# Zero matmuls on TensorE in the first waits of an eight-core decoder kernel

**Profile.** How to read it: one execution, slowest core, us unless ns; L and a number is a source line. 1 busy time by engine, 2 the same in 40 slices (tenths; PEclk the granted TensorE clock), 3 DMA queues, 4 the chain that set the end, 5 groups by cost and what they waited for, 6 DMA issues and landing times.

```text
span 439.8 us, 7244 instructions; the slowest of 8 cores (431.7 to 439.8 us)
## 1 busy us (share of the span) xinstructions
PE 385.5 (88%) x2851; PEld 275.4 (63%) x2851; DVE 277.7 (63%) x577; ACT 200.7 (46%) x432; POOL 114.4 (26%) x127
## 2 busy tenths in 40 slices
PE   2899989978889999978998998869899987899994
PEld 1467878545566668954355787757445545568883
DVE  5599997767777736876978899773022358333403
ACT  2576422286666616227902990135878506222100
POOL 3480010067867653200003023235100013010000
PEclk9999999999999999999999999899999999988887
DMA  7670034000000000000020000002400098000000
GB/s 201 205 241 0 0 109 132 1 1 1 2 1 9 1 1 3 0 29 1 1 72 12 14 1 0 0 1 39 102 1 3 26 264 261 1 1 0 0 1 24
DMA packets 17963, 19.43 MB, mean 44 GB/s; under 512 B 6402, under 2 KB 15277, under 8 KB 17930
## 3 DMA queue, kind: packets, MB, share of 16 engines
q1 hardware_dynamic: 16042, 16.34, 12.9%
q10 hardware_dynamic: 1888, 2.63, 2.1%
HBM read 18.71 MB, written 0.26 MB: 43 GB/s over the span
## 4 chain that ended last, share of the span: by engine, by line
PE 41%; DVE 24%; issue 15%; ACT 10%; POOL 6%; DMA 2%; SPq 0%; POOLq 0%; DVEq 0%; ACTq 0%
PE PS L415 24%; DVE R L1900 4%; PE PS L915 4%; ACT R L1567 3%; DVE R L1914 3%; POOL R L1255 3%; PE PS L634 3%; ACT R L1452 2%; DMA R<-in_xT_dram 2%; DVE nm L1798 2%; DVE st L1631 2%; PE PS L618 2%; PE PS L594 2%; POOL XT L1272 1%; DVE XT L1681 1%
## 5 line engine op out<-in xcount | busy, mean ns | idle before, releaser
L1210 POOL TENSOR_TENSOR rstd<-ve,nhalf 128x2 f32<-128x2 f32 (+1 forms) x20 | 15.3, 767 | 191.3 <-DVE ve L1638 182.8
L1452 ACT ACTIVATE R<-PS,nm 128x256 f32<-128x256 f32 x80 | 36.7, 473 | 27.2 <-DVE nm L1798 25.7
L1255 POOL TENSOR_TENSOR R<-R,rs 128x1024 f32<-128x1024 f32 x20 | 37.6, 1892 | 33.9 <-DVE rs L1805 33.9
L415 PE MATMUL PS<-R 128*128 128x256 f32 (+1 forms) x168 | 44.0, 420 | 2.1 <-ACT R L1467 0.7
L415 PEld LDWEIGHTS PS<-R 128*128 128x128 f32 x168 | 33.9, 205 | 10.8 <-issue 1.8
L1798 DVE TENSOR_REDUCE nm<-PS 128x4 f32<-128x1024 f32 x20 | 24.4, 1225 | 16.5 <-PE PS L594 9.3
L1567 ACT ACTIVATE R<-PS 128x1024 f32<-128x1024 f32 x32 | 31.0, 1021 | 7.1 <-PE PS L915 7.0
L1815 DVE COPY R<-PS 128x512 f32<-128x512 f32 x40 | 27.3, 687 | 10.2 <-PE PS L618 10.1
L634 PE MATMUL PS<-R 128*64 128x128 f32 x320 | 26.3, 285 | 3.2 <-DVE R L1815 3.1
L618 PE MATMUL PS<-ident,R 128*128 128x128 f32 x160 | 25.8, 285 | 3.6 <-POOL R L1255 3.6
L425 PE MATMUL PS<-zeros 128*128 128x512 bf16 x111 | 27.5, 383 | 0.0
(11 more groups left out here) (272 smaller groups left out, 818.8 us busy)
## 6 DMA issues: line engine op xcount, KB each, us to landing
R<-in_K_rwkv_dram SPq DMA_DIRECT2D x2, 1024.0 KB, 12.1
R<-in_V_rwkv_dram SPq DMA_DIRECT2D x2, 1024.0 KB, 16.6
R<-in_wqkv_l_dram SPq DMA_DIRECT2D x3, 512.0 KB, 11.3
R<-in_fside_dram SPq DMA_DIRECT2D x2, 616.0 KB, 8.4
X<-in_x_dram SPq DMA_DIRECT2D x4, 256.0 KB, 4.9
R<-in_xT_dram SPq DMA_DIRECT2D x1, 1024.0 KB, 9.5
R<-in_w_fcT_dram SPq DMA_DIRECT2D x1, 1024.0 KB, 9.5
R<-in_w_projT_dram SPq DMA_DIRECT2D x1, 1024.0 KB, 11.9
```

The costliest lines, as they stand in the source:

```text
L415: ins = mm(dst, lhsT, rhs, start=(first and i == 0), stop=(last and i == len(pairs) - 1))
L1255: pool.tensor_tensor(E[:, i % 2, h:h + 4], E[:, i % 2, h:h + 4], rs[:, i % 2, h:h + 4].unsqueeze(2).to_broadcast([P, 4, KEYS]), ALU.mult). ...
L1452: ins = act.activation(E[:, i % 2, x], s[:, e, j], ACT.Exp, bias=nm[:, i % 2, x:x + 1], accum_out=sm[:, i % 2, x:x + 1])
```

**Starting point.**

| | us |
|---|---|
| median of three runs | 437.84 |
| the three runs | 437.84, 437.66, 455.7 |
| the profiled execution, its own time | 441.69 |
| its span, slowest core (core 2) | 439.8 |
| spans of cores 0 to 3 (granted clock) | 436.4 (0.983), 435.2 (0.983), 439.8 (0.972), 439.6 (0.972) |
| spans of cores 4 to 7 (granted clock) | 435.7 (0.983), 431.7 (0.994), 432.8 (0.993), 435.1 (0.987) |
| TensorE busy on core 2 | 385.5 (88% of the span) |
| VectorE, ScalarE, GpSimd busy on core 2 | 277.7, 200.7, 114.4 |

**Task.**

```python
def route(rt, num):
    scores = jnp.einsum('bnd,d->bn', x, rt)
    idx = jnp.argsort(scores, axis=-1)
    ...
xl = (x - mu) / jnp.sqrt(var + 1e-05) * ln_g + ln_b
q, k, v = jnp.split(xl @ wqkv_l, 3, -1)      # 1024 x 256 by 256 x 1536
...                                          # local attention over windows of 64
sq, iq = route(rt_q, NQ)                     # 256 queries and 256 keys picked
skv, ikv = route(rt_kv, NKV)
...                                          # full attention among them, added at their places
x = _layernorm(x + _L0_attn_ref(x, ...), axis=-1)
... # cross attention, feed-forward, and the second layer's three sub-layers
```

**Change tried.** Units 0 and 1 get 11 and 3 zero matmuls ahead of their wait, and 6 more stand ahead of the waits for the routing vectors and the transposed tokens. The zeros are written by GpSimd as the fifth constant instead of as the nineteenth, and the counts that the engines wait for are raised by one where that moves them. Nothing that is computed changes.

```diff
-FIRST_CONSTS = 4
-MASK_CONSTS = 6
+FIRST_CONSTS = 5
+MASK_CONSTS = 7
 CONSTS = 19
...
-            turn(0, XN, A)
-            turn(1, XN, A)
+            turn(0, XN, A, spins=11)
+            turn(1, XN, A, spins=3)
+            spin(6, V.banks[0])
             pe.wait_ge(rtb_ready, 1)
             pe.wait_ge(ld_xT, 16)
             routes(0)
...
             seq(pool.memset(nhalf[:], -0.5))
             seq(pool.memset(ident[:], 0.0))
             sel(ident[:], ALU.not_equal, 1.0, 0, [[-1, P]], 1)
+            seq(pool.memset(zeros[:], 0.0))
             assert steps[0] == FIRST_CONSTS
...
             seq(pool.memset(vpad0[:], 0.0))
             seq(pool.memset(unseen[:], NEG))
-            seq(pool.memset(zeros[:], 0.0))
             assert steps[0] == CONSTS, steps[0]
```

**Outcome.** New time over old: 1.0284, so slower.

| | before | after |
|---|---|---|
| median, us | 438.25 | 450.29 |
| single runs, us | 437.84, 437.66, 455.7, 438.67 | 448.46, 449.77, 450.89, 450.82 |
| ratio | | 1.0284, 95% interval 1.0253 to 1.0315 |
| profiled execution, its time and longest span | 441.69, 439.8 | 448.46, 446.7 |

The change made the kernel 2.8% slower. In the profiled execution the loss sits on cores 0 to 3 alone; in three other executions it sits on all eight, and in a fifth on all but cores 2 and 3.

The account below looks back on a forecast made before the run. The prediction took TensorE as the path from 20.44 us, after early waits for data. Starting the projection 1.7 us sooner gave 437.84 - 1.7 = 436.1 us, range 434.4 to 438.4.

Parts of the forecast that it names:

- The clock would be up before the scores: Before the first route scores: zero matmuls raise TensorE's clock by 12.47 us, saving up to 2.7 us of 6.30.
- The projection would start at about 18.7 us instead of 20.44: Projection start: 1.7 us sooner, limited by the first weight split ending at 18.61 and ScalarE's score copies.
- What the projection gains reaches the end: From 20.44 us TensorE is the path, unbroken to 59.95, so the 1.7 us gained at the projection's start reaches the end.
- The memset costs nothing: At the start: the added memset delays only TensorE's start, by 0.52 us, in which it has no work.
- The sum 437.84 - 1.7 = 436.1: Whole kernel: the time before less the projection's 1.7 us earlier start gives the forecast 436.1 us.
- The rival: Last eighth of the core: clock fall comes sooner or on more cores, losing 2 to 3 us; no separate chance.

Follow-up runs that it names:

- the change on the second chip: The change unaltered, run again on another chip beside the kernel before: 18 of 20 pairs fallen, median 452.59 us, ratio 1.0323.

**Why the prediction was wrong.**

The main cause of the outcome: the change makes TensorE's granted clock fall to 0.81 of full speed, in pairs of cores, 3.7 to 5.3 us after the first route scores begin at full clock, and it stays there for about 160 us (16.8 to 177 us on core 0). With the change 35 of 40 pairs of cores had a mean clock under 0.96 in ten executions on two occasions, against 14 of 156 for the kernel before. One fallen pair is enough, since the slowest core is the time: 450.29 us against 438.25, where 436.1 was forecast.

- **The clock would be up before the scores: right on seven of eight cores.** The eight matmuls took 3.67 us, where they took 6.30 before, most of them at the lower clock. On core 4 the clock was back at 0.50 during most of the scores, and they took 5.37 us.
- **The projection would start at about 18.7 us instead of 20.44, held there by the weights' split and the copies of the scores: right on the whole, with the gain sized too large from one core.** It started at 18.56 on core 0, with GpSimd's splits back to back from 16.09 and ScalarE's two copies from 15.92 to 16.98. The median of the eight cores went from 20.2 to 18.8, which is 1.4 us and not 1.7; single cores went from 2.2 us sooner (core 6) to 0.8 later (core 4).
- **What the projection gains reaches the end: right where the clock held.** Core 6, whose clock stayed up, ran its stretch of 102 projection matmuls from 33.63 us where it had begun at 35.86 before, in 24.06 us both times, and ended at 430.6 us against 432.8, 2.2 us sooner at both places. With zeros multiplied in place of the first scores, the executions without a fall were 0.25% faster than the kernel before, about 1.1 us, so the forecast gain was there, but smaller than 1.7.
- **The memset costs nothing: right.** The change without its zero matmuls took 437.80 us beside 437.81, ratio 1.0008.
- **The sum 437.84 - 1.7 = 436.1: here the prediction failed.** It took every other duration as unchanged, so that it held only if the granted clock stayed up. On core 0 the same 102 matmuls took 27.01 us instead of 24.06, and the core ended at 446.7 us against 436.4 before, though its projection started 1.4 us sooner (18.56 against 19.99). The loss alone is about 10.3 + 1.4 = 11.7 us, an estimate from that core's two traces.
- **The rival named the fall, with the wrong price and the wrong chance.** It said that added activity could bring the fall of the clock forward or to more cores, and put 2 to 3 us on it, from the 4 us by which the cores without a late fall were shorter. But that late fall began at about 388 us and was cut off after about 49 us, as the program ended. How long a whole one lasts was not to be seen there. It is 160 us, costs about 12, and came in each of the five executions, at least on two pairs, where the forecast gave a loss of over 2% a chance of 2 in 100.
- **A number in the table of the time before was passed over.** One of the three timed runs of the kernel before took 455.7 us, 18 us more than the others. Its clocks are not on record. But in all ten later executions of the same kernel that took 450 us or more one to three pairs had fallen, and in none of the other 29. That run was a hint of what a fall can cost.

What makes it fall, by the runs: not the zero matmuls by themselves (with eleven of them, and the scores at half clock in 5.77 us, 0 of 40 pairs fell, and the time was 437.65 us; with 41 ahead of the scores they ran 9.01 us at full clock and no core fell in them). Not a moment in the program: with the scores moved from 12.7 to 18.7 us, behind an idle stretch, the fall moved from 16.8 to 23.7 us, and 28 of 32 pairs fell. Not the projection, which on all 36 fallen cores of the traces had not begun. What is left is the real scores at full clock.

That last step is argued in part. With zeros multiplied in their place, at the same clock and time, 6 of 40 pairs fell, which fits. But the change itself was not run beside this kernel and the one with eleven zero matmuls, and on their chip real scores right behind 41 zero matmuls gave 1 of 16. So the comparison that would show it, real scores and zeros in the change side by side on one chip, is missing. The real scores also don't suffice: on three cores of the change's profiled execution they ran at full clock and nothing fell. An idle stretch right before the real work seems to make a fall likelier: on one chip 18 of 20 pairs with it, 13 of 24 without; on another 13 of 16 and 10 of 24.

The Trainium skill, "TensorE: Matmul & The Clock Gate", section "Seeing it yourself", tells of a peak-current limiter that takes a die to 13/16 of the clock soon after a third core starts dense matmuls, depends on the data, and is not tripped by zeros. The level (0.81) agrees with these runs, and that zeros do not trip it agrees with 9.01 us of zero matmuls at full clock on eight cores without a fall. Two points do not: here pairs of cores fall and not always the die (cores 0 and 1 at 0.81 while 2 and 3 stayed at 1.00), and the eight cores' projection at full clock, 24.06 us without a break on core 2 before, did not trip it in that execution. The measurements decide.

What stays open: why the kernel before, which has the same projection at full clock from 20.44 us, seldom falls. By its durations it comes to full clock in the midst of real work, towards the end of its first scores (6.30 us, where all eight at the lower clock would take twice 3.60, an estimate), and the changed kernel comes to real work from zeros or from idling. A step in the load would fit that, and fits the effect of the idle stretch. But no kernel was run that raised the load by degrees at full clock, so this is argued and not shown. Whether the chip matters is open too: the kernel with 41 zero matmuls had 1 of 16 pairs fallen on one chip and 10 of 24 on another, in four and six executions.

**What to carry to other kernels.**

Before warming TensorE up ahead of the first real matmuls on all cores, weigh the few microseconds at its lower clock (1 to 2 us gained here) against a fall of the granted clock that lasts for 160 us and costs 12. Take a granted clock of 0.81 anywhere in the profile before, even at the very end, or one timed run far above the others, as a warning. A change that brings dense real matmuls to full clock sooner then wants the clock of every core looked at in several executions, not only the median time. A fall that is cut off by the end of the program tells nothing of its length. And when an effect comes and goes from one execution to the next, run the change itself beside each of its variants on one chip: without that, a variant that seems harmless may only have met a quiet chip.

**What the runs showed of the hardware that was not expected.**

- An early fall of the granted clock to 0.81 has a length of its own: 160 us after onset at 16.8 us, and again about 160 us (23.6 to 183.8 us) with the scores delayed to 18.95; 158.7 to 160.5 us on the 36 fallen cores of the traces. It does not end with the 3.67 us of scores that came before it, and full clock comes back while TensorE works on, 2.00 us busy in the stretch from 174 to 176 us.
- It takes neighbouring pairs of cores (0 and 1 at 452.4 and 452.6 us, 2 and 3 at 438.4 and 439.0 us in one execution).
- After eleven zero matmuls alone the clock of core 0 went back to 0.50 between 10 and 12 us, with only two short sets of transposes (0.66 us each) in between. With the three and six further zero matmuls of the change it stayed up until the scores on core 0, but not on core 4, which was idle for 1.99 us before its scores.
- On top of a fall the clock can drop to 0.50 for a while under work without a break. On cores 6 and 7 of the change on the second chip it did so for about 3.4 us, and the projection's first 24 matmuls took 7.87 us, where the fallen cores beside them took 6.56. Core 7, in stretches of 2 us:

```profile
18.00:20.00 2.00, 1.85 (x7) 0.64 0.84 254
20.00:22.00 2.00, 2.00 (x6) 0.50 1.05 333
22.00:24.00 2.00, 2.00 (x8) 0.77 0.99 381
```
